# Graph attention on one core: row additions for two PSUM banks at once, from row groups of 32x128

**Profiler page.** How to read it: one execution, slowest core, us unless ns; L and a number is a source line. 1 busy time by engine, 2 the same in 40 slices (tenths; PEclk the granted TensorE clock), 3 DMA queues, 4 the chain that set the end, 5 groups by cost and what they waited for, 6 DMA issues and landing times. The chain is left out here.

```text
span 6504.1 us, 195328 instructions
## 1 busy us (share of the span) xinstructions
PE 6276.8 (97%) x70742; PEld 2334.9 (36%) x70743; DVE 6103.8 (94%) x10265; ACT 5851.4 (90%) x6490; POOL 1432.3 (22%) x1191
## 2 busy tenths in 40 slices
PE   5689999999999999999999999999999999999998
PEld 3433333333333333333333333333333333333333
DVE  4489999999999999999999999999999999999998
ACT  4489999998999999998999989999899999999998
POOL 1122222222222222222222222222222222222222
PEclk9999999999999999999999999999999999999999
DMA  3222222222222222222222222222222222222222
GB/s 124 98 82 75 70 69 74 70 78 65 71 77 71 76 66 78 70 71 70 72 76 72 78 64 69 78 72 76 64 78 72 69 72 70 78 70 71 72 70 61
DMA packets 331794, 481.49 MB, mean 74 GB/s; under 512 B 17692, under 2 KB 199860, under 8 KB 331572
## 3 DMA queue, kind: packets, MB, share of 16 engines
q1 hardware_dynamic: 331572, 478.38, 25.2%
HBM read 442.80 MB, written 35.52 MB: 74 GB/s over the span
## 5 line engine op out<-in xcount | busy, mean ns | idle before, releaser
L781 DVE SCALAR_TENSOR_TENSOR ps<-bank,table,work 128x512 f32<-128x512 f32 x8192 | 5597.6, 744 | 196.8 <-PE bank L1013 111.8
L531 ACT ACTIVATE ps<-ps,shift,w_scale 128x1024 f32<-128x1024 f32 x4096 | 4754.2, 1239 | 72.9 <-DVE ps L781 72.6
L1027 PE MATMUL bank<-ps,table 128*32 128x512 f32 x16384 | 4234.8, 593 | 9.6 <-ACT ps L531 8.6
L1032 PE MATMUL bank<-ps,table 128*2 128x512 f32 x16384 | 4234.4, 593 | 0.0
L1013 PE MATMUL bank<-drow,sel 128*32 128x512 bf16 x32768 | 2710.4, 381 | 27.6 <-issue 18.0
L426 POOL TENSOR_TENSOR work<-work,pen 128x512 f32<-128x512 f32 x1026 | 1322.1, 1289 | 4707.5 <-DVE pen L773 4707.5
L1013 PEld LDWEIGHTS bank<-drow,sel 128*32 128x32 bf16 x32768 | 882.5, 96 | 2475.0 <-issue 1485.5
L1027 PEld LDWEIGHTS bank<-ps,table 128*32 128x32 f32 x16384 | 949.4, 110 | 518.4 <-issue 195.9
L524 ACT ACTIVATE work<-bank 128x512 f32<-128x512 f32 x1025 | 606.5, 592 | 378.3 <-PE bank L1002 378.3
L1032 PEld LDWEIGHTS bank<-ps,table 128*2 128x2 f32 x16384 | 741.6, 85 | 478.6 <-issue 171.3
L1002 PE MATMUL bank<-eye,work 128*128 128x128 f32 x4100 | 676.9, 288 | 47.4 <-POOL work L426 45.6
(11 more groups left out here) (117 smaller groups left out, 592.3 us busy)
## 6 DMA issues: line engine op xcount, KB each, us to landing
work<-in_adj_dram SPq DMA_DIRECT2D x257, 1024.0 KB, 5.3
table<-table_dram SPq DMA_DIRECT2D x512, 296.0 KB, 2.9
table_dram<-work SPq DMA_DIRECT2D x64, 148.0 KB
ps<-in_x_dram SPq DMA_DIRECT2D x8, 1024.0 KB, 11.8
plain_dram<-work SPq DMA_DIRECT2D x64, 128.0 KB, 1.7
resid_dram<-work SPq DMA_DIRECT2D x64, 128.0 KB
resid<-resid_dram SPq DMA_DIRECT2D x16, 512.0 KB, 5.1
out_dram<-result SPq DMA_DIRECT2D x16, 512.0 KB, 3.8
```

The lines of the kernel that those rows point to most:

```text
L531: nc.scalar.activation(ps[:, h, 2 * two:2 * two + 2, :], ps[:, h, 2 * two:2 * two + 2, :], ACT.Exp, bias=shift[:, h:h + 1], scale=w_scale[ ...
L781: v.scalar_tensor_tensor(ps[:, h, at % 4, :], V[at % 4][:, :], table[:, at // 2, at % 2, H * HW + h:H * HW + h + 1], tbl[:, at % 4, bass.d ...
L1027: mm(NUM[h // G][g:g + D, :], table[:, u, j, h * HW:h * HW + D], ps[:, h, 2 * (u % 2) + j, :], start=(j == 0 and h in fresh), stop=False, ...
L1032: ins = mm(DEN[g:g + 2, :], table[:, u, j, c:c + 2], ps[:, h, 2 * (u % 2) + j, :], start=(j == 0 and h in fresh and h < G), stop=False, sk ...
```

**Starting point.**

| | us |
|---|---|
| measured, median of 3 | 6519.84 (6515.35 to 6520.19) |
| the profiled execution's own time | 6505.97 |
| its span | 6504.1 |
| TensorE busy | 6276.8 (97%), 70742 matmuls |
| VectorE busy | 6103.8 (94%) |
| ScalarE busy | 5851.4 (90%) |
| GpSimd busy | 1432.3 (22%) |
| DMA | mean 74 GB/s |

**Task.**

```python
# N = 8192 nodes, 256 features, H = 8 heads, D = 32
h0 = maximum(layernorm(x), 0)
h = (h0 @ W.T).reshape(n, H, D)
s_src = einsum('nhd,hd->nh', h, a_src); s_dst = einsum('nhd,hd->nh', h, a_dst)
attn = s_src[:, None, :] + s_dst[None, :, :] + adj[:, :, None] * We[:, 0] + be
attn = where((adj > 0)[:, :, None], attn, -inf)
attn = softmax(leaky_relu(attn, 0.2), axis=1)
out = x + einsum('ijh,jhd->ihd', attn, h).reshape(n, H * D) + h0 @ Wr.T + br
```

**Change tried.** Before, a row addition was four matmuls with the same moving rows, each into 32 of the bank's 128 partitions (a column group of 32). Now sel is 128 columns wide and it and drow are held twice, in partitions 0 to 23 and 32 to 55. One matmul with 32 rows and 128 columns of weights does a whole bank, and a second one, from the other 32 rows, does another bank right behind it. Additions go in pairs: (k 7 of the last round, k 0), (k 1, k 2), (k 3, k 4), (k 5, k 6). The scores of a pair wait for both. Pair (1, 2) waits for the end of score 7 of the last round, pair (3, 4) for score 1, pair (5, 6) for score 3. ScalarE's exponential takes its scale from a register in place of a column, and GpSimd adds the results of the last block after 16 tiles of a block in place of 8. The penalty stays on VectorE.

```diff
-        sel = sb("sel", [P, H, D], BF16)
+        sel = sb("sel", [P, H, P], BF16)
 ...
             def load_drow(ib, half):
-                sp.dma_start(drow[0:NS, half, :], split_dram[:, :, bass.ds(ib * IB, IB)]
-                             .rearrange("k h i -> (k h) i")).then_inc(drow_here[half], 16)
+                for at in (0, D):
+                    sp.dma_start(drow[at:at + NS, half, :], split_dram[:, :, bass.ds(ib * IB, IB)]
+                                 .rearrange("k h i -> (k h) i")).then_inc(drow_here[half], 16)
 ...
-            for k in range(3):
-                gp.wait_ge(sel_step, 2 * k + 1)
+            for n in range(6):
+                base = -(n % 3) * H - n // 3 * D
+                gp.wait_ge(sel_step, 2 * n + 1)
                 gp.affine_select(out=sel[:, :, :], in_=sel[:, :, :], compare_op=ALU.not_equal, fill=1.0,
-                                 base=-k * H, pattern=[[-1, H], [0, D]], channel_multiplier=1).then_inc(sel_step, 1)
-                gp.wait_ge(sel_step, 2 * k + 2)
+                                 base=base, pattern=[[-1, H], [0, P]], channel_multiplier=1).then_inc(sel_step, 1)
+                gp.wait_ge(sel_step, 2 * n + 2)
                 gp.affine_select(out=sel[:, 1:, :], in_=sel[:, 1:, :], compare_op=ALU.not_equal, fill=-1.0,
-                                 base=-k * H, pattern=[[-1, H - 1], [0, D]], channel_multiplier=1).then_inc(sel_step, 1)
+                                 base=base, pattern=[[-1, H - 1], [0, P]], channel_multiplier=1).then_inc(sel_step, 1)
 ...
             def block(ib, half, first=False):
                 eight(ib * T)
+                eight(ib * T + 8)
                 if not first:
                     finish(ib - 1, resid_here, ib * 16)
-                with gp.Fori(1, OCTS) as o:
+                with gp.Fori(2, OCTS) as o:
 ...
+            scales = []
+            for h in range(H):
+                reg = nc.scalar.alloc_register(f"w_scale{h}")
+                nc.scalar.reg_load(reg, w_scale[0:1, h:h + 1].bitcast(I32))
+                scales.append(reg)
 ...
-                                     bias=shift[:, h:h + 1], scale=w_scale[:, h:h + 1]).then_inc(p_ready, 1)
+                                     bias=shift[:, h:h + 1], scale=scales[h]).then_inc(p_ready, 1)
 ...
-                    score(r, 0, 0, i, r * 8 + 1, pair - 4 if even else None)
+                    score(r, 0, 0, i, r * 8 + 2, pair - 4 if even else None)
-                    score(r, 1, 3, (i - 1) % 8, r * 8 + 2, pair - 2 if not even else None)
+                    score(r, 1, 3, (i - 1) % 8, r * 8 + 4, pair - 2 if not even else None)
-                    score(r, 2, 6, (i - 2) % 8, r * 8 + 3, pair - 6 if even else None)
+                    score(r, 2, 6, (i - 2) % 8, r * 8 + 4, pair - 6 if even else None)
-                    score(r, 3, 1, i, r * 8 + 4, pair - 4 if even else None)
+                    score(r, 3, 1, i, r * 8 + 6, pair - 4 if even else None)
-                    score(r, 4, 4, (i - 1) % 8, r * 8 + 5, pair - 2 if not even else None)
+                    score(r, 4, 4, (i - 1) % 8, r * 8 + 6, pair - 2 if not even else None)
-                    score(r, 5, 7, (i - 2) % 8, r * 8 + 6, pair - 4 if even else None)
+                    score(r, 5, 7, (i - 2) % 8, r * 8 + 8, pair - 4 if even else None)
-                    score(r, 6, 2, i, r * 8 + 7, pair - 4 if even else None)
+                    score(r, 6, 2, i, r * 8 + 8, pair - 4 if even else None)
-                    score(r, 7, 5, (i - 1) % 8, r * 8 + 8, pair if not even else None)
+                    score(r, 7, 5, (i - 1) % 8, r * 8 + 10, pair if not even else None)
 ...
-            def add_row(at, h, half):
-
-                for g in range(G):
-                    ins = mm(V[at % 4][g * D:(g + 1) * D, :], sel[:, h, :], drow[:, half, :],
-                             start=False, stop=False, skip_group_check=True)
-                ins.then_inc(v_ready, 1)
-
-            def next_row(r, k, at, h, half):
-
-                pe.wait_ge(e_ready, r * 8 + (k + 1))
-                add_row(at % 8, h, half)
+            def add_rows(*tiles):
+
+
+                for n, (at, h, half) in enumerate(tiles):
+                    rows = slice(n * D, n * D + D)
+                    mm(V[at % 4][:, :], sel[rows, h, :], drow[rows, half, :],
+                       start=False, stop=False, skip_group_check=True).then_inc(v_ready, 2 // len(tiles))
 ...
+            def no_rows(r, n):
+
+                pe.wait_ge(v_ready, r * 8 + 2 * n)
+                pe.sem_inc(v_ready, 2)
+
+            def scored(r, k):
+
+                pe.wait_ge(e_ready, r * 8 + (k + 1))
 
             def one_round(r, i, half, of_one, of_two, late, b, c, d, finishing=None, step=None, begin=False):
 
 
 
                 pe.wait_ge(kept, r + 1)
-                add_row(i, 0, half)
+                if of_two is not None:
+                    scored(r - 1, 4)
+                    add_rows((i - 2, 5, of_two), (i, 0, half))
+                else:
+                    add_rows((i, 0, half))
                 if not begin:
-                    pe.wait_ge(e_ready, r * 8 - 2)
+                    scored(r - 1, 5)
                 prepare(r + 1, (i + 1) % 8)
                 if step is not None:
                     turn_sums(finishing, step)
-                if of_one is not None:
-                    next_row(r - 1, 6, i - 1, 3, of_one)
-                else:
-                    no_row(r, 1)
                 late()
                 if of_two is not None:
-                    next_row(r - 1, 7, i - 2, 6, of_two)
-                else:
-                    no_row(r, 2)
+                    scored(r - 1, 7)
+                    add_rows((i - 1, 3, of_one), (i - 2, 6, of_two))
+                elif of_one is not None:
+                    scored(r - 1, 6)
+                    add_rows((i - 1, 3, of_one))
+                else:
+                    no_rows(r, 1)
                 b()
-                next_row(r, 0, i, 1, half)
                 if of_one is not None:
-                    next_row(r, 1, i - 1, 4, of_one)
-                else:
-                    no_row(r, 4)
+                    scored(r, 1)
+                    add_rows((i, 1, half), (i - 1, 4, of_one))
+                else:
+                    scored(r, 0)
+                    add_rows((i, 1, half))
                 c()
+                scored(r, 3)
                 if of_two is not None:
-                    next_row(r, 2, i - 2, 7, of_two)
-                else:
-                    no_row(r, 5)
-                next_row(r, 3, i, 2, half)
+                    add_rows((i - 2, 7, of_two), (i, 2, half))
+                else:
+                    add_rows((i, 2, half))
                 d()
-                if of_one is not None:
-                    next_row(r, 4, i - 1, 5, of_one)
-                else:
-                    no_row(r, 7)
```

More of the change, by code:

```diff
@@ L331, in block @@
                 load_resid(ib)
-                sp.wait_ge(v_ready, ib * (8 * T) + 19)
+                sp.wait_ge(v_ready, ib * (8 * T) + 16)
                 load_drow((ib + 1) % NIB, 1 - half)
@@ L346, in _ @@
             sp.wait_ge(adj_here[0], (NT // 8 + 1) * 16)
-            sp.wait_ge(drow_here[0], (NIB // 2 + 1) * 16)
+            sp.wait_ge(drow_here[0], (NIB // 2 + 1) * 32)
             sp.wait_ge(out_done, 16 * NIB + 16)
@@ L1109, in sums_second @@
                     add_heads(1, (5, one), (0, this))
-            def no_row(r, n):
-                pe.wait_ge(v_ready, r * 8 + n)
-                pe.sem_inc(v_ready, 1)
+            def no_rows(r, n):
[3 more added lines that the diff above has]
+                pe.wait_ge(e_ready, r * 8 + (k + 1))
             def one_round(r, i, half, of_one, of_two, late, b, c, d, finishing=None, step=None, begin=False):
                 pe.wait_ge(kept, r + 1)
-                add_row(i, 0, half)
+                if of_two is not None:
[3 more added lines that the diff above has]
+                    add_rows((i, 0, half))
                 if not begin:
-                    pe.wait_ge(e_ready, r * 8 - 2)
+                    scored(r - 1, 5)
                 prepare(r + 1, (i + 1) % 8)
@@ L1184, in block_and_rows @@
             def block_and_rows(ib, half, first=False):
-                pe.wait_ge(drow_here[half], ib * 8 + (16 - 8 * half))
+                pe.wait_ge(drow_here[half], ib * 16 + (32 - 16 * half))
                 block(ib, half, first)
             pe.wait_ge(tab_ready, T)
-            pe.wait_ge(sel_step, 7)
+            pe.wait_ge(sel_step, 13)
             clear_sums()
@@ L1194, in _ @@
             last = 1
-            no_row(NT, 0)
-            next_row(NT - 1, 6, -1, 3, last)
+            scored(NT - 1, 4)
+            add_rows((-2, 5, last))
             sums_plain(NT - 2, 3, 14)
-            next_row(NT - 1, 7, -2, 6, last)
-            no_row(NT, 3)
+            scored(NT - 1, 7)
+            add_rows((-1, 3, last), (-2, 6, last))
```

(21 more changed lines are left out.)

**Estimate beforehand.** VectorE and TensorE were taken as limits together. At most 195 us of VectorE gaps, less up to 80 us of new waits and a good part kept by block-end restarts, gave about 60 us net: 6460 us, range 6390 to 6610.

**Effect.** Change in run time: +3.6%.

The kernel became slower: 6752.92 us (median of 4 runs, 6750.52 to 6758.4) against 6519.94 us; ratio 1.036, 95% interval 1.0342 to 1.0378. The profiled execution's span is 6748.7 us at a mean granted clock of 0.994, as before. One of the four runs of the kernel with the new matmuls in the old order (second experiment) took 8791.5 us at a granted clock of 0.632, against 0.99 in its other three; without it the median is 6741.2 us in place of 6742.9.

What follows compares the result with a forecast made beforehand.

Steps and rivals of the forecast that it cites:

- That TensorE would be freed of about 0.85 us a tile: Row additions on TensorE: halved streaming removes some 0.85 of about 1.7 us a tile, so TensorE stops being a limit.
- two row groups stream at the same time: Paired row additions on TensorE: the condition for halving their streaming, about 1.7 us a tile.
- That the paired waits sit at the edge: Two pairs a tile must land within 1.36 us; 1.19 plus 0.1 to 0.2 us needed, 0 to 0.08 us new waits.
- That only VectorE's gaps could be won, up to 195 us: VectorE: only 112 us of waits for row additions and 85 us of small gaps winnable, at most about 195 us.
- That the later result addition is off the path: GpSimd's result addition, moved later in a block, is off the path; no size given.
- That the register scale acts on ScalarE alone: The exponential's register scale acts on ScalarE, which has some 0.4 us a tile to spare.
- row groups one after the other at 6720 us: Tight pairs land 0.2 us later, twice a tile, adding 0.2 us or more; about 6720 us; slower: 0.28.

**Why the prediction was wrong.**

**That TensorE would be freed of about 0.85 us a tile: this is the step that failed.** It took the halved streaming of the additions for the whole of the effect. The halving is real: a pair of 32x128 matmuls with another pair behind it holds TensorE for 0.23 us, where two additions of four matmuls held it for 0.43. But the head sums around it use the array as 128x32 (128 rows, 32 columns), and each change between the two shapes costs time. A pair with head sums behind it holds 0.32 us, and a step of head sums, followed by a pair, grew from 0.86 to 0.98 us. Of the 0.86 us a tile that the streaming saved, 3 x 0.10 + 4 x 0.12 = 0.78 us went back (the fourth pair stands ahead of the transposition, where a change of shape had cost 0.10 us before too). TensorE's work fell from 5.86 to 5.79 us a tile only. Beside these changes the weight loads of the additions were no longer ahead of their matmuls; they started together (both at 3071.58 us).

**The main cause, shown by the runs.** With the changed kernel's order and waits, and as much streamed time, but in the shape of the head sums (half of the columns added, the others left out), the time was 6419.7 us in place of 6752.9. With the 32x128 matmuls alone, in the old order, it was 6742.9 us. With a second pair of the new shape ahead of each, which adds matmuls but no change of shape, a pair's place grew by the 0.22 us streamed and by nothing else. The order isn't free either: with it and the old matmuls, whose pair holds 0.43 us, the kernel took 7072.6 us. The change of shape between additions and sums is the loss. The Trainium skill, page "TensorEngine Tiling (Array Packing)", section "Key Properties", says that changing the tiling mode, unlike changing the tile, drains TensorE. The traces agree that such a change costs time, with 0.10 us at the way out of a pair and 0.12 us more in the head sums; whether a drain is what takes it, they don't show. The prediction's condition that two row groups stream at the same time held: two matmuls of 0.385 us were over in 0.39 us. The Trainium skill, page "TensorE: Matmul & The Clock Gate", Part 3, says the same of matmuls in different row groups, with starts some 4 ns apart; the trace agrees.

**That the paired waits sit at the edge.** The prediction had 0 to 0.08 us of new waits a tile from pairs that must land within one score. One pair did bring a wait, (1, 2), and 0.42 us of it, but not because landing took longer: 0.46 us from start to score, against the 0.45 assumed. TensorE reached it late, 3.19 us after the pair (5, 6), which itself could not start before score 3 had ended. The prediction priced each pair's window by itself and not the way from one to the next, on which five of the changes of shape lie. That way of 3.19 us, 0.46 us, and 2.46 us for scores 1 to 3 and the penalty make the round of 6.11 us, where 5.86 had been.

**That only VectorE's gaps could be won, up to 195 us.** This fits what the runs show: with half of the columns added in the head sums' shape, rounds took 5.77 us with VectorE busy 11.37 of 11.54 us, and that kernel took 98 us less than the one before, of which 1024 x (5.86 - 5.77) = 92 us lie in the rounds.

**That the later result addition is off the path.** Wrong by the traces, and in the change's favour. With it and the register scale undone the changed kernel took 6820.6 us, 68 us more, all at the block ends, where GpSimd waited 5.14 us for the last block's sums with a tile unmasked behind it. TensorE idled 2.01 us for that tile, its granted clock fell to 0.50 in this idle time and stood there until about 2008.5 us, and a block took 4.7 us more. In a profile, GpSimd at 22% busy looks free; but it took its instructions one after another, and the wait held up the tile behind it (the tile's addition began at 2001.41 us, when the result addition ended).

**That the register scale acts on ScalarE alone.** Right: the exponential went from 1239 to 1146 ns, the rounds stayed at 6.11 us with either.

**The rival that was named, row groups one after the other at 6720 us,** lies near the measured time but for the wrong reason: they did run together. Either side of the shape seems to be enough for the cost: ahead of the 128x128 transposition two 128x32 additions, which differ from it in width alone, held 0.54 us in place of 0.43, and a 32x128 pair, which differs in height alone, 0.32 in place of 0.23. What stays open: whether that holds between additions and head sums too, as no run kept one side there; and what the moved result addition alone would bring to the kernel before, where a block end cost 8.8 us over its steady rounds, against 12.6 us in the changed kernel with the addition in its old place and 7.9 us with it moved.

**What to carry to other kernels.**

Before small matmuls are repacked, look at the shape of the array that their neighbours use: here each visit to another shape and back cost about 0.22 us, as much as the repacking saved on a pair of additions (0.43 to 0.22 us), so repacking pays only if neighbours change with it or visits are rare. When engines wait for each other in turn, add up the whole way round, with the durations between the waits, and not each wait's own window. An engine with much idle time that takes its instructions in the order of the program, as GpSimd did here, still needs its waits placed where nothing urgent stands behind them.

**What the runs showed of the hardware that was not expected.**

- Weight loads of the 32x128 pairs behind 128x32 head sums started with their matmul (3071.58 us both); in the kernel before, loads of the 128x32 additions behind the same sums started 0.43 us ahead of theirs (3005.06 and 3005.49 us).
- After TensorE had idled from 2000.72 to 2002.73 us at a block end, its granted clock stood at 0.50 up to 2008.5 us, though in the same trace idle times of 0.91 us left it at 1.00.
- A single 32x128 addition cost TensorE the same 0.31 us as two at once, in the kernel with the old order.
- An exponential over 128x1024 took 93 ns less with its scale from a register than from a column (1146 against 1239 ns). The Trainium skill, page "ScalarE: Activation LUTs", section "What ACT_TABLE_LOAD costs", gives about 93 ns for each pointer operand; the traces agree.
